# Adding one block of attention probabilities to another by an accumulating transfer in place of two GpSimd additions

**Profile.** The page is one execution under the profiler, slowest core; times in us unless marked ns, Lnnn a source line. Parts: engine busy times, 40 slices in busy tenths (PEclk is TensorE's granted clock), DMA queues, the critical chain, the costliest instruction groups (busy, mean ns, idle before and its releaser), DMA issues.

```text
span 2265.3 us, 36026 instructions
## 1 busy us (share of the span) xinstructions
PE 2218.1 (98%) x12280; PEld 1517.1 (67%) x12280; DVE 1662.7 (73%) x5002; ACT 999.1 (44%) x1950; POOL 919.6 (41%) x559
## 2 busy tenths in 40 slices
PE   7999999999999999999999999999999999999998
PEld 6888888655555555555555555537888888888887
DVE  6977778868888888888888888845656555555554
ACT  4222222157777777777777777770101010101010
POOL 0000000058878788887888887760101010101010
PEclk9999999989999999999999999999999999999999
DMA  6555554543433442343233233246323232323220
GB/s 238 183 188 194 203 185 141 170 116 98 109 92 86 114 109 75 102 109 98 61 95 90 72 77 95 59 155 191 98 88 97 87 98 86 99 87 99 86 81 28
DMA packets 179837, 257.02 MB, mean 113 GB/s; under 512 B 15446, under 2 KB 105686, under 8 KB 179306
## 3 DMA queue, kind: packets, MB, share of 16 engines
q1 hardware_dynamic: 179510, 254.87, 38.1%
q10 hardware_dynamic: 180, 0.33, 0.0%
HBM read 166.89 MB, written 87.20 MB: 112 GB/s over the span
## 4 chain that ended last, share of the span: by engine, by line
PE 71%; ACT 4%; DVE 3%; POOL 1%; issue 1%; DMA 1%; SPq 0%; ACTq 0%; POOLq 0%; DVEq 0%
PE pf L1409 30%; PE pa L1146 12%; PE pa L242 11%; PE pa L1130 11%; PE pa L1170 5%; ACT probs L1235 4%; DVE xm L261 2%; PE pf L1434 1%; POOL probs L1101 1%; DMA xk<-recip_d 1%; SPq L1308 0%; PE pa L251 0%; POOL probs L1087 0%; DVE late L1275 0%; DVE yt_lo L1554 0%
## 5 line engine op out<-in xcount | busy, mean ns | idle before, releaser
L1235 ACT ACTIVATE probs<-pa,slope 128x512 f32<-128x512 f32 (+3 forms) x1536 | 773.3, 587 | 247.9 <-PE pa L1130 154.1
L261 DVE CUSTOM_DVE_ANT_0 xm<-pa,xm 128x128 bf16<-128x128 f32 (+1 forms) x1488 | 750.7, 554 | 137.1 <-PE pa L242 124.1
L1101 POOL TENSOR_TENSOR probs<-probs 128x1024 f32<-128x1024 f32 x252 | 687.2, 2727 | 107.8 <-PE pa L1146 87.1
L1506 POOL TENSOR_TENSOR yb<-y,xm 128x1024 f32<-128x1024 f32 x32 | 76.6, 2394 | 647.4 <-DVE z L1519 632.5
L1146 PE MATMUL pa<-probs,v 128*32 128x512 f32 (+3 forms) x3072 | 309.5, 498 | 2.9 <-POOL probs L1087 2.9
L1463 ACT ACTIVATE ln<-ln 128x1 f32<-128x1 f32 x64 | 13.0, 203 | 490.3 <-DVE ln L1539 490.3
L1087 POOL TENSOR_SCALAR_AFFINE_SELECT probs<-probs 128x512 f32<-128x512 f32 x256 | 159.3, 634 | 111.0 <-ACT probs L1235 111.0
L1409 PE MATMUL pf<-ff_lo,xk 128*128 128x512 f32 x512 | 199.8, 390 | 0.0
L1080 POOL MEMSET credit<- 128x1 f32 x4 | 0.2, 98 | 460.2 <-POOLq L350 460.2
L672 ACT ACTIVATE q_hi<-ps,qscale 128x512 fp32r<-128x512 f32 x64 | 43.9, 688 | 285.4 <-PE ps L568 267.7
L1409 PE MATMUL pf<-fo_hi,xk 128*128 128x512 f32 x512 | 164.7, 393 | 0.0
(11 more groups left out here) (155 smaller groups left out, 4265.7 us busy)
## 6 DMA issues: line engine op xcount, KB each, us to landing
xm<-in_L_attn_hidden_states SPq DMA_DIRECT2D x8, 2048.0 KB, 9.3
q_hi_d<-q_hi SPq DMA_DIRECT2D x64, 256.0 KB, 2.0
q_lo_d<-q_lo SPq DMA_DIRECT2D x64, 256.0 KB, 2.4
att_d<-att SPq DMA_DIRECT2D x64, 256.0 KB
xm<-in_L_attn_hidden_states SPq DMA_DIRECT2D x32, 512.0 KB, 3.7
out<-z SPq DMA_DIRECT2D x32, 512.0 KB, 2.6
q<-q_hi_d SPq DMA_DIRECT2D x62, 256.0 KB, 5.8
xq<-q_hi_d SPq DMA_DIRECT2D x44, 256.0 KB, 4.9
```

Source lines behind the costliest of these rows:

```text
L261: nc.vector.tensor_tensor_reduce(out=unused[:, 0:keys], in0=bank[:, 0:keys], in1=sh.distance[:, d0:d0 + keys], scale=1.0, scalar=-3e38, op ...
L1101: nc.gpsimd.tensor_tensor(o, o, probs[:, source % PR, h0:h1, 0:N], ALU.add).then_inc(add_done, 1)
L1235: nc.scalar.activation(probs[:, n % PR, h, 0:N], sc_ps[sc_ring.bank[use]][:, at:at + N], ACT.Exp, scale=slope[:, bass.ds(g * HPG + h, 1)]) ...
L1506: nc.gpsimd.tensor_tensor(yb[:, :], y[:, u, :], bias[:, :], ALU.add).then_inc(yb_done, 1)
```

**Starting point.**

| What | Value |
|---|---|
| Median of 3 runs (lowest to highest) | 2265.79 us (2265.57 to 2265.9) |
| Span of the profiled execution, first to last instruction | 2265.3 us |
| TensorE busy, share of the span | 2218.1 us, 98% |
| VectorE busy | 1662.7 us, 73% |
| ScalarE busy | 999.1 us, 44% |
| GpSimd busy | 919.6 us, 41% |
| The 252 GpSimd additions of probabilities | 687.2 us |
| TensorE busy in 437 to 1550 us (attention) | 1095.47 of 1113 us |
| GpSimd busy there | 844.88 us |

**Task.**

```python
scores = jnp.einsum('bqhd,bkd->bhqk', q, k) * scale
scores = jnp.where(causal[None, None], scores + alibi[None], NEG_INF)
probs = jax.nn.softmax(scores, axis=-1)
attn = jnp.einsum('bhqk,bkd->bqhd', probs, v).reshape(B, S, H)
x = _layernorm(x + attn @ Wo, axis=-1)
x = _layernorm(x + jnp.einsum('bsd,od->bso', x, w_q) + bias, axis=-1)
```

**Change tried.** The two additions of unit 7 to unit 8, each for two of the four heads, leave GpSimd's list. At the same place GpSimd issues one transfer from the slot of unit 7 to the slot of unit 8, 128 partitions x 2048 float32, which adds to what is there. The row sums of unit 8, and the exponentials that reuse the slot of unit 7, wait on the transfer's semaphore. The last of the 32 passes has neither the additions before nor the transfer now. The diff without the lines that only look up a name:

```diff
-        ("cut", 8), ("cut", 9), ("add", 7, 8, 2, 4), ("add", 7, 8, 0, 2),
+        ("cut", 8), ("cut", 9), ("send", 7, 8),
         ("cut", 11), ("add", 11, 9, 0, 4), ("cut", 10), ("add", 10, 9, 0, 4),
...
+    def sent(t):
+
+        return sum(("send", 7, 8) in pool_steps(e) for e in range(t + 1))
...
+            def send(t, source, to):
+
+                pool.wait_ge(pv_done, block_done["V", to, t])
+                pool.wait_ge(exp_done, t * EXPS + (EXPS + HPG * (source + 1)))
+                pool.dma_start(probs[:, to % PR, :, :], probs[:, source % PR, :, :], accum_op=ALU.add).then_inc(sent_added, 16)
...
                 if n == 0:
                     pe.wait_ge(vector_added, t + 1)
+                elif n == 8 and ("send", 7, 8) in pool_steps(t):
+                    pe.wait_ge(sent_added, 16 * sent(t))
                 elif (t, n) in added_to:
                     pe.wait_ge(add_done, added_to[t, n])
...
                         if on == 1:
                             act.wait_ge(vector_added, ot + 1)
+                        if on == 7 and ("send", 7, 8) in pool_steps(ot):
+                            act.wait_ge(sent_added, 16 * sent(ot))
                         if (ot, on) in read_by_add:
                             act.wait_ge(add_done, read_by_add[ot, on])
```

More of the change, by code:

```diff
@@ L1002, in attend @@
         att_done, sums_done, add_done = sem("att_done"), sem("sums_done"), sem("add_done")
-        vector_added = sem("vector_added")
+        vector_added, sent_added = sem("vector_added"), sem("sent_added")
         sums_back, recip_done = sem("sums_back"), sem("recip_done")
@@ L1106, in body @@
                         cut(t, step[1])
+                    elif step[0] == "send":
+                        send(t, step[1], step[2])
                     else:
```

**Effect.** Run time went up by 2.9%.

| | before | after |
|---|---|---|
| Median | 2265.85 us (4 runs, 2265.57 to 2272.07) | 2331.16 us (4 runs, 2330.54 to 2338.96) |
| Ratio, 95% interval | | 1.0294 [1.0281, 1.0306] |
| Profiled execution, its own time; span | not recorded; 2265.3 us | 2330.54 us; 2328.8 us |
| TensorE busy | 2218.1 us (98%) | 2233.2 us (96%) |
| GpSimd busy | 919.6 us | 799.9 us |

What follows compares the result with a forecast made beforehand. The prediction took TensorE to bound the kernel, with the transfer missing a deadline: sums 2.0 us late in 31 passes, 62 us, of which 45 us stay lost and removed additions bring nothing, giving 2310 us, range 2263 to 2385 us.

Steps and rivals of the forecast that it cites:

- GpSimd is behind by nothing; the removed additions bring nothing.: GpSimd's additions, 4.8 us per pass, are not on the path that sets the end; removing them gains nothing.
- A deadline of about 6.05 us, or TensorE stands still.: Between the addition's start at 1022.25 us and unit 8's row sums at 1028.30 us, the transfer must land.
- It has to read source and destination, so between 5.6 and 9.3 us; I take 8 us.: Unit 7 to 8 transfer: plain 1,024 KB 5.6 us; reading 2,048 KB about 9.3 us at most; 8 us with issue.
- The sums start 2.0 us late in 31 passes, 62 us.: Unit 8's row sums on TensorE wait 2.0 us for the transfer in each of 31 passes, 62 us.
- Some of that comes back, since behind a stall TensorE finds its operands ready; I count 45 us as lost.: After each wait TensorE recovers some time, its operands being ready; of 62 us late, 45 us is lost.
- The strongest way to the other side: it lands within its 6 us, about 2262 us.: Counter-case: quiet DMA engines land the transfer in time, no sum waits, lighter GpSimd hands over last cuts sooner; about 2262 us.

**Why the prediction was right in its direction, and what it mis-sized.**

**The main cause.** The kernel became 65.3 us slower because the row sums that read the block of exponentials called unit 8 now wait for the transfer in each of the 31 passes. It lands 6.9 us after GpSimd's issue (median), about 1 us after TensorE, whose order is fixed, reaches the sums. The waits sum to 47.2 us, and the matmuls took 15.1 us more, 12.6 of them in the five passes in which the granted clock fell to 1.2 GHz behind a long wait. That is 62.3 of the 63.5 us in the span. With only half of the block sent and the other half added on GpSimd as before, the transfer landed in 4.4 us and ahead of the sums, and the kernel took 2262.5 us against 2265.7, at a mean clock of 0.992; with a plain transfer of the full block, which copied unit 8 onto itself and left unit 7 out of the sums, it landed in 4.6 us and the kernel took 2265.12 us, at 0.994. So it is the landing time against the deadline that costs, not that a transfer is there. Moving the sums of unit 8 one step later in TensorE's order confirmed it less cleanly: 2299.99 us with the transfer, but 2294.67 us with the additions, since the later place costs by itself.

**"GpSimd is behind by nothing; the removed additions bring nothing."** Right to within some 4 us. GpSimd's busy time fell from 919.6 to 799.9 us and to 791.0 us with the plain transfer, and that kernel's time stayed within 0.9994 [0.9983, 1.0005] of before. That the half-sent kernel is 3 us faster, and that the plain transfer still made TensorE wait 4.1 us in all, leaves room for a gain of that size, no more.

**"A deadline of about 6.05 us, or TensorE stands still."** Right in substance. In the changed kernel the transfer was issued 1027.14 us into the span, and TensorE was ready for the sums 5.90 us later, at 1034.13 - 1.09 = 1033.04 us; it stood still until the landing.

**"It has to read source and destination, so between 5.6 and 9.3 us; I take 8 us."** An adding transfer did take longer than a plain one, but the size was too large. Adding took 6.9 us for 1,024 KB and 4.4 us for 512 KB, a plain transfer of 1,024 KB 4.6 us: half the block added, which reads as much as the full block copied, takes about as long as it. The packets of the full adding transfers took 6.8% of the 16 DMA engines' time, those of the plain ones, with the same 32.51 MB, 3.7%, and those of the half ones 3.6%. That fits a price by the bytes read; no run separates the second read from the addition itself. The estimate for a plain transfer, 5.6 us, interpolated between loads of 512 and of 2,048 KB, was 1.0 us too high, and the 8 us taken for the adding one 1.1 us. The time that the issue takes on GpSimd, for which the forecast had no price, was 0.874 us and lies within the 6.9 us. The section on the path that GpSimd issues by, of the Trainium skill's page "DMA: Bandwidth & Descriptors" ("Anatomy of one DMA — SWDGE (gpsimd) path"), fits a transfer to 2.0 us and its bytes at 436 GB/s: an estimate of 4.4 us for 1,024 KB, and of 6.8 us if the bytes read, 2,048 KB, are counted. The trace agrees with both, 4.6 and 6.9 us. The page "Collectives: The Full Stack" of the Trainium skill ("The bandwidth ceiling: the fold count and why AG ≠ RS ≠ AR") puts the lower rate of a reduce-scatter, whose transfers add, down to two source reads and not to the addition; the three landings here agree with that, without proving it.

**"The sums start 2.0 us late in 31 passes, 62 us."** The typical lateness was 1.0 us. Transfers of up to 9.1 us raised the mean to 47.2/31 = 1.5 us; a single price per pass had no term for them. All 12 that took 7.0 us or more ran beside a load of instructions, which only two of the other 19 did.

**"Some of that comes back, since behind a stall TensorE finds its operands ready; I count 45 us as lost."** This is the step that failed. Nothing of the waits came back: their 47.2 us are in the span in full. The transfers of five regular passes, issued from 536.8 to 707.1 us, are 170.3/5 = 34.06 us apart, where the first additions that they replace are (1483.32 - 495.74)/30 = 32.92 us apart in the kernel before: the difference is the wait of 1.0 us and 0.1 us more. There was little to give back: over 496 to 1488 us, about 30 passes, TensorE had been idle for only 992.00 - 985.61 = 6.4 us. And a long stall cost more than itself: behind four waits of 3.2 to 3.3 us and one of 2.6 us the clock was at 1.2 GHz for a while, which makes up most of the 15.1 us of longer matmuls. The forecast of 2310 us came out 21 us short because the lateness was taken too large, by 15 us, the return was counted where there was none, 17 us, and the longer matmuls were left out, 15 us; some 3 us of the measured difference lie in none of these terms. That the figure came this near is in part luck: the first two errors cancel but for 2 us.

**"The strongest way to the other side: it lands within its 6 us, about 2262 us."** It did not land in time, but the price was near: when half of the block was sent and landed in time, the kernel took 2262.5 us. Whether GpSimd's earlier cuts gave that gain, as forecast, is not shown.

**What to carry to other kernels.**

Before handing an off-path addition to a transfer, read two starts from the timeline: when its input is ready and when the engine that bounds the kernel reads its output; the transfer's issue and landing have to fit between, with room for late ones. Price an accumulating transfer as a copy of twice the bytes: here 512 KB added landed in 4.4 us, 1,024 KB copied in 4.6 us and 1,024 KB added in 6.9 us. Where it does not fit, send the part that does, rather than move the reader, whose place may matter for other reasons.

**What the runs showed of the hardware that was not expected.**

- Of transfers that were alike, most landed in 6.8 to 6.9 us, and some in 8.4 to 9.1 us. In the one looked at closely, 747 to 749 us, the DMA engines' share was 0.06 to 0.08, about one engine of 16. All 12 that took 7.0 us or more had a load of instructions (8 or 16 KB) in their traffic, and two of the other 19; that it holds the engine back is likely but not shown. The plain transfers spread from 4.4 to 6.8 us, and the six for which TensorE waited, of 6.4 us and more, had such a load too.
- The granted clock fell behind each of the four longest waits (3.2 to 3.3 us), and once behind a wait of 2.6 us (0.85 and 0.81 in 1370 to 1390 us), but not behind another wait of 2.6 us (1.00 in 1480 to 1500 us).
- The issue of an accumulating transfer occupied GpSimd for 0.874 us whether 1,024 or 512 KB were sent, that of a plain one for 0.567 us.
- Moving one group of eight row sums by one step of TensorE's order cost 29 us without any transfer.
